# A two-layer decoder with sparse experts: scatter and gather of half 0's parcels one tile at a time, and a new order of all steps

### Which function is being tuned?

```python
x = x + L0_attn(layernorm(x))            # 16 heads of 8, causal, 16 sequences of 64
x = x + L0_xattn(layernorm(x), ctx)      # one head
x = x + L0_ffn(layernorm(x))             # sigmoid codes, top 2 of 8 experts
x = x + L1_attn(layernorm(x))            # 16 heads of 8, causal, position bias
x = x + L1_xattn(layernorm(x), ctx)      # 8 heads of 64
# L1_ffn, on h = layernorm(x):
raw_gate = softmax(h @ gate)             # 16 experts
mask = one_hot(top_k(raw_gate, 3)).sum()
g = mask * raw_gate / sum(mask * raw_gate)
hidden = relu(einsum('btd,edh->bteh', h, W1) + b1)      # 128 -> 256, each expert
expert_out = einsum('bteh,ehd->bted', hidden, W2) + b2
x = x + einsum('bte,bted->btd', g, expert_out)
```

### What does the change do?

Each `scat` step now scatters one tile (three indirect DMAs), each `gath` step gathers one tile, and `comb` handles two tiles, waiting for a semaphore of its own pair of gathers. The instructions and the bytes are the same. The order of all steps is new: half 1 runs further behind half 0. At the end of layer 1's cross-attention, half 1's softmax steps (`xexp1.4` to `xexp1.7`) now stand between and after half 0's scatter steps, where before most of them stood ahead of `rank.0`; the parcel groups are all done by `out1.5.1`, where before the last was done at `out1.11.1`; and the gathers stand between the last experts of half 1. Both versions, cut:

```diff
 ORDER = """
-... scores.0.0 v.0.0 split0 ck1.0.1 exp.0.0 scores.0.4 v.0.1 scores.0.1
+... scores.0.0 qk0.1 rms0.1 cv0.1 scores.0.1 exp.0.0 v.0.1 ck0.0 weights.0.0 scores.0.2
...
-enc.1 s2c.1 gates.0.0 up0.0.0 mul0.0.0 up0.0.1 down0.0.0 mul0.0.1 route.0.1
+values.0.7 gates.0.0 up0.0.0 estat.1.1 stats.1.1 mul0.0.0 up0.0.1 enorm.1.1
...
-turn.6.0 route.1.0 pick.1.0 xw1.6 rank.0 gates.1.0 cv1.6 xw1.7 cv1.7 xo1.5 xo1.6 scat.0 xo1.7 xp1.4
-xp1.5 wload.1.0 xp1.6 xp1.7 estat.6.1 stats.6.1 fetch.0.0 fetch.1.0 xin.0.0 enorm.6.1
+route.1.0 pick.1.0 xq1.1 rank.0 gates.1.0 ck1.3.1 xs1.4 scat.0.0 rows1.0 xexp1.4 xs1.5 scat.1.0
+xexp1.5 cv1.7 scat.2.0 xw1.4 xs1.6 xexp1.6 xo1.4 wload.0.0 xw1.5 scat.3.0 xs1.7 xexp1.7 xo1.5
+xp1.4 xw1.6 xp1.5 split1.3 xo1.6 xw1.7 xp1.6 wload.1.0 xo1.7 fetch.0.0 fetch.1.0 xin.0.0
...
-hidx.6.0 outx.5.0 outx.6.0 keep.5.0 rows1.0 hid1.12.1 out1.12.1 hid1.13.1 hid1.14.1 keep.6.0
-gath.0 out1.13.1 out1.14.1 hid1.15.1 out1.15.1 fin1.1 comb.0 fin1.0
+out1.5.1 split1.7 outx.6.0 keep.6.0 hid1.6.1 split1.8 hid1.7.1 out1.6.1 out1.7.1 split1.9 hid1.8.1
+hid1.9.1 gath.0.0 out1.8.1 gath.1.0 split1.10 split1.11 out1.9.1 split1.12 hid1.10.1 comb.0.0
+hid1.11.1 gath.2.0 out1.10.1 split1.13 hid1.12.1 out1.11.1 hid1.13.1 split1.14 out1.12.1 gath.3.0
+hid1.14.1 out1.13.1 split1.15 comb.1.0 fin1.0 hid1.15.1 out1.14.1 out1.15.1 fin1.1
 """
...
                 elif kind == "scat":
+                    t = step[1]
                     pool.wait_ge(slots_filled, 16 * len(range(0, PARCELS * P, TOK)))
                     pool.wait_ge(slots_ready, 1)
-                    for t in tiles(h):
-                        pool.wait_ge(xn_ready, normed_count(6, t))
-                        for k in range(K1):
-                            pool.indirect_dma_start(slots_x[:], by_slot(K1 * own_tile(t) + k), xn[:, t, :], None).then_inc(scattered, 16)
+                    pool.wait_ge(xn_ready, normed_count(6, t))
+                    for k in range(K1):
+                        pool.indirect_dma_start(slots_x[:], by_slot(K1 * t + k), xn[:, t, :], None).then_inc(scattered, 16)
                 elif kind == "gath":
                     for p in range(2):
                         pool.wait_ge(yb_stored[p], 16 * len(GROUPS[p::2]))
-                    for n in range(TPH * K1):
-                        pool.indirect_dma_start(yg[:, n, :], None, slots_y[:], by_slot(n)).then_inc(gathered, 16)
+                    t = step[1]
+                    for n in range(K1 * t, K1 * t + K1):
+                        pool.indirect_dma_start(yg[:, n, :], None, slots_y[:], by_slot(n)).then_inc(gathered[t // 2], 16)
...
-            def combine(h):
+            def combine(p, h):
 
-                dve.wait_ge(gathered, 16 * TPH * K1)
+                dve.wait_ge(gathered[p], 16 * 2 * K1)
                 await_read(dve, ("rows1", h))
                 for k in range(K1):
-                    for i, t in enumerate(tiles(h)):
-                        last = dve.scalar_tensor_tensor(x[:, t, :], yg[:, K1 * i + k, :], gk[:, t, k:k + 1], x[:, t, :], ALU.mult, ALU.add)
-                        if k == K1 - 1 and i % 2 == 1:
-                            last.then_inc(comb_ready, 1)
+                    for t in (2 * p, 2 * p + 1):
+                        last = dve.scalar_tensor_tensor(x[:, t, :], yg[:, K1 * t + k, :], gk[:, t, k:k + 1], x[:, t, :], ALU.mult, ALU.add)
                     if k < K1 - 1:
                         link(last)
+                last.then_inc(comb_ready, 1)
```

More of the change, by code:

```diff
@@ L71 @@
 ORDER = """
-stats.0.0 norm.0.0 stats.0.1 fills turn.0.0 fold qk0.0 norm.0.1 turn.0.1 rms0.0 qk0.1 ck1.0.0 fillv rms0.1 qkT0.0 qkT0.1 expand.0.0 expand.0.1 scores.0.0 v.0.0 split0 ck1.0.1 exp.0.0 scores.0.4 v.0.1 scores.0.1 cv0.0 ck0.0 ck1.1.0 scores.0.5 cv0.1 weights.0.0 split1.0 exp.0.4 exp.0.1 scores.0.2 values.0.0 weights.0.4 scores.0.6 weights.0.1 exp.0.5 scores.0.3 values.0.4 values.0.1 exp.0.2 weights.0.2 values.0.2 exp.0.3 weights.0.5 scores.0.7 estat.1.0 weights.0.3 exp.0.6 values.0.5 values.0.3 weights.0.6 exp.0.7 stats.1.0 ck0.1 enorm.1.0 norm.1.0 values.0.6 estat.1.1 weights.0.7 turn.1.0 values.0.7 xq0.0 ck1.2.0 stats.1.1 xs0.0 xt0.0 enorm.1.1 norm.1.1 turn.1.1 xo0.0 split1.1 xq0.1 stats.2.0 sums xs0.1 ck1.1.1 norm.2.0 xt0.1 turn.2.0 xo0.1 stats.2.1 split1.2 enc.0 norm.2.1 s2c.0 turn.2.1 route.0.0 pick.0.0 enc.1 s2c.1 gates.0.0 up0.0.0 mul0.0.0 up0.0.1 down0.0.0 mul0.0.1 route.0.1 down0.0.1 up0.0.2 up0.0.3 pick.0.1 mul0.0.2 gates.0.1 down0.0.2 mul0.0.3 up0.1.0 mul0.1.0 up0.1.1 down0.1.0 mul0.1.1 down0.0.3 down0.1.1 up0.1.2 c2s.0 up0.1.3 mul0.1.2 down0.1.2 mul0.1.3 dec.0 down0.1.3 stats.3.0 inner.3.0 stats.4.0 cv1.0 c2s.1 dec.1 cv1.4 stats.3.1 norm.4.0 ck1.2.1 turn.4.0 qk1.0 inner.3.1 stats.4.1 expand.1.0 ck1.3.0 norm.4.1 cv1.1 scores.1.0 turn.4.1 cv1.5 qk1.1 expand.1.1 exp.1.0 v.1.0 scores.1.1 v.1.1 weights.1.0 scores.1.4 cv1.2 cv1.3 scores.1.2 values.1.0 exp.1.1 weights.1.1 exp.1.4 scores.1.5 scores.1.3 exp.1.2 weights.1.4 values.1.1 weights.1.2 exp.1.5 values.1.4 scores.1.6 exp.1.3 weights.1.5 values.1.2 scores.1.7 weights.1.3 exp.1.6 values.1.5 values.1.3 weights.1.6 oT.0 exp.1.7 values.1.6 pr.0 stats.5.0 weights.1.7 ck1.3.1 values.1.7 oT.1 norm.5.0 turn.5.0 pr.1 stats.5.1 xq1.0 norm.5.1 xs1.0 turn.5.1 xs1.1 xexp1.0 xexp1.1 xq1.1 xw1.0 xs1.2 xs1.4 xexp1.2 xw1.1 xexp1.4 xo1.0 xs1.3 xs1.5 xo1.1 xexp1.3 xp1.0 xw1.2 xw1.4 xexp1.5 split1.3 xp1.1 xo1.2 xs1.6 xw1.3 xp1.2 estat.6.0 xexp1.6 xo1.3 xw1.5 xs1.7 xp1.3 stats.6.0 wload.0.0 enorm.6.0 xo1.4 norm.6.0 xexp1.7 turn.6.0 route.1.0 pick.1.0 xw1.6 rank.0 gates.1.0 cv1.6 xw1.7 cv1.7 xo1.5 xo1.6 scat.0 xo1.7 xp1.4 xp1.5 wload.1.0 xp1.6 xp1.7 estat.6.1 stats.6.1 fetch.0.0 fetch.1.0 xin.0.0 enorm.6.1 xin.1.0 norm.6.1 hidx.0.0 turn.6.1 xcut.1 hidx.1.0 fetch.2.0 outx.0.0 wload.2.0 fetch.3.0 route.1.1 pick.1.1 hid1.0.1 keep.0.0 hid1.1.1 xin.2.0 out1.0.1 gates.1.1 outx.1.0 out1.1.1 fetch.4.0 split1.4 split1.5 rows1.1 hid1.2.1 keep.1.0 wload.3.0 xin.3.0 hidx.2.0 hid1.3.1 out1.2.1 hid1.4.1 fetch.5.0 outx.2.0 split1.6 out1.3.1 hid1.5.1 out1.4.1 split1.7 out1.5.1 hidx.3.0 hid1.6.1 wload.4.0 split1.8 xin.4.0 hid1.7.1 split1.9 out1.6.1 out1.7.1 hid1.8.1 outx.3.0 hidx.4.0 hid1.9.1 keep.2.0 fetch.6.0 wload.5.0 out1.8.1 split1.10 split1.11 hid1.10.1 xin.5.0 outx.4.0 split1.12 hidx.5.0 wload.6.0 keep.3.0 out1.9.1 keep.4.0 split1.13 hid1.11.1 out1.10.1 xin.6.0 out1.11.1 split1.14 split1.15 hidx.6.0 outx.5.0 outx.6.0 keep.5.0 rows1.0 hid1.12.1 out1.12.1 hid1.13.1 hid1.14.1 keep.6.0 gath.0 out1.13.1 out1.14.1 hid1.15.1 out1.15.1 fin1.1 comb.0 fin1.0
@@ new lines @@
```

(5 more changed lines are left out.)

### What does the profiler show before the change?

The page is one execution under the profiler, slowest core; times in us unless marked ns, Lnnn a source line. Parts: engine busy times, 40 slices in busy tenths (PEclk is TensorE's granted clock), DMA queues, the critical chain, the costliest instruction groups (busy, mean ns, idle before and its releaser), DMA issues.

```text
span 317.9 us, 7337 instructions
## 1 busy us (share of the span) xinstructions
PE 272.2 (86%) x2798; PEld 203.7 (64%) x2798; DVE 190.6 (60%) x612; ACT 161.7 (51%) x298; POOL 123.1 (39%) x142
## 2 busy tenths in 40 slices
PE   1987998978899988989988994867899999999870
PEld 0773577644444553658854883457899999999760
DVE  4559999977776379799656986502263332224144
ACT  1276986645535535787646753052754354642410
POOL 2760883662000333265434262274203142114670
PEclk9999999999999999999999997557999999999995
DMA  7920280000000000000000026012276457764122
GB/s 242 418 91 2 66 294 2 3 0 3 0 0 2 1 1 0 2 2 2 2 4 2 2 62 207 10 56 72 65 217 173 143 132 195 199 179 129 51 59 74
DMA packets 17266, 25.17 MB, mean 79 GB/s; under 512 B 1552, under 2 KB 10512, under 8 KB 16912
## 3 DMA queue, kind: packets, MB, share of 16 engines
q1 hardware_dynamic: 16464, 23.12, 23.4%
q0 software_dynamic: 768, 1.57, 1.7%
HBM read 21.61 MB, written 4.85 MB: 83 GB/s over the span
## 4 chain that ended last, share of the span: by engine, by line
PE 53%; DVE 19%; issue 8%; POOL 8%; ACT 6%; DMA 4%; POOLq 0%; DVEq 0%; SPq 0%; ACTq 0%
PE banks L713 47%; POOL slots_x L682 3%; DVE sc L1302 3%; POOL yg L687 3%; DVE top L1307 3%; PE banks L892 2%; PE banks L797 2%; ACT pT L1120 1%; DVE stats L1285 1%; ACT q1T L1120 1%; DMA xg<-slots_x 1%; DVE x L1319 1%; DVE x L1418 1%; DMA yg<-slots_y,slot_i 1%; DVE kexp L1474 1%
## 5 line engine op out<-in xcount | busy, mean ns | idle before, releaser
L695 POOL TENSOR_TENSOR sc<-sc,top 128x1024 f32<-128x1024 f32 x16 | 30.4, 1907 | 30.4 <-DVE top L1307 30.4
L1591 DVE SCALAR_TENSOR_TENSOR x<-banks,rl,x 128x128 f32<-128x128 f32 x64 | 18.0, 344 | 40.2 <-PE banks L713 40.2
L642 POOL TENSOR_TENSOR w1r<-ws,zero 128x256 fp32r<-128x256 f32 x16 | 9.8, 614 | 81.6 <-DMA ws<-in_experts 50.7
L1120 ACT ACTIVATE pT<-banks 128x512 f32<-128x512 f32 (+1 forms) x42 | 22.8, 583 | 23.8 <-PE banks L713 16.2
L1120 ACT ACTIVATE hid<-banks,ws 128x512 f32<-128x512 f32 x32 | 20.8, 703 | 27.2 <-PE banks L713 27.1
L713 PE MATMUL banks<-ws,hid 128*128 128x128 f32 x256 | 30.8, 275 | 1.7 <-ACT hid L1120 1.7
L713 PEld LDWEIGHTS banks<-ws,hid 128*128 128x128 f32 x256 | 30.0, 192 | 3.1 <-issue 2.6
L713 PE MATMUL banks<-xr,w1r 128*128 128x512 f32 x96 | 25.8, 407 | 0.0
L713 PE MATMUL banks<-pack_ctx 96*64 96x256 f32 (+2 forms) x116 | 23.1, 433 | 0.0
L1302 DVE SCALAR_TENSOR_TENSOR sc<-banks,masks 128x512 f32<-128x512 f32 x32 | 20.5, 681 | 0.4 <-PE banks L713 0.3
L1307 DVE TENSOR_REDUCE top<-sc 128x16 f32<-128x1024 f32 x16 | 19.5, 1220 | 1.7
(11 more groups left out here) (217 smaller groups left out, 588.3 us busy)
## 6 DMA issues: line engine op xcount, KB each, us to landing
wx<-in_experts SPq DMA_DIRECT2D x27, 257.0 KB, 3.8
ws<-in_experts SPq DMA_DIRECT2D x16, 257.0 KB, 3.0
slots_x<-in_x SPq DMA_DIRECT2D x3, 512.0 KB, 6.2
xg<-slots_x SPq DMA_DIRECT2D x6, 256.0 KB, 3.1
slots_y<-yb SPq DMA_DIRECT2D x6, 256.0 KB, 4.1
pack_ctx<-in_ctx SPq DMA_DIRECT2D x1, 1281.0 KB, 10.4
masks<-in_masks SPq DMA_DIRECT2D x1, 1024.0 KB, 7.9
pack_f<-in_f SPq DMA_DIRECT2D x1, 1006.5 KB, 12.4
```

The costliest lines, as they stand in the source:

```text
L695: pool.tensor_tensor(s, s, bc(top[:, slot(h), :].unsqueeze(2), [P, NH, S]), ALU.subtract).then_inc(shifted, 1)
L1120: read_out(act.activation(dst, bank(name) if src is None else src, func, **kw), name)
L1591: last = dve.scalar_tensor_tensor(x[:, t, :], by_tile(bank(name))[:, i, :], rl[:, t, e:e + 1], x[:, t, :], ALU.mult, ALU.add)
```

### How long did it take before?

| quantity | value |
|---|---|
| time, median of 3 runs | 322.27 us (321.22 to 324.31) |
| profiled execution: its time / its span | 319.6 us / 317.9 us |
| TensorE busy (matmul) | 272.2 us, 86% of the span |
| VectorE, ScalarE, GpSimd busy | 190.6, 161.7, 123.1 us |
| TensorE clock granted, mean | 0.952 of full speed |
| chain that ended last, by engine | PE 53%, DVE 19%, issue 8%, POOL 8%, ACT 6%, DMA 4% |

### What was expected?

The prediction took TensorE, busy for 86% of the span, to bound the kernel. It summed 322.3 - 6 (tail) - 9 (scatter) = 307 us, the rest at zero, 8 times in 10 between 296 and 320 us.

### Did it help?

The kernel now needs 3.2% less time.

The changed kernel takes 313.72 us (median of 5 runs, 309.23 to 319.52) against 322.27 us before (5 runs, 321.22 to 325.13): ratio 0.968, 95% interval 0.962 to 0.974, faster by 3.2%. All ratios here leave out executions over 1.5% above the fastest of their kernel, in the first series the two at 318.47 and 319.52 us; with all five in, the two medians give 0.973. The profile shown here is the longest of the five, at the lowest mean clock (0.930), so its span is no measure of the gain.

A forecast was written before the change was run, and what follows sets the result against it.

The forecast's parts named there:

- The tail: After TensorE's last product: gathers and sums hide behind half 1's experts, end 3.5 us later instead of 9.4, about 6 us less.
- The scatter: From 190 to 220 us: some 17 us lost, half 1's cross-attention fills the wait, half taken back, 9 us.
- an earlier start: Before the scatter: most of half 1's cross-attention is kept for the scatter, so `rank` comes earlier; within the 9 us.
- The front: Layer 0's attention spread over the feed-forward stage: gains and losses put at zero, uncertainty some 6 us.
- The way to the other side: Half 0 alone in its attention: TensorE waits, clock falls, some 20 us lost against 15 won, 327 us; slower 0.10.

The follow-up runs named there:

- the first series: Five runs of the changed kernel against the kernel before: 313.72 us against 322.27 us, ratio 0.968.
- the two series: The changed kernel measured twice against the kernel before: 313.72 us against 322.27 us (ratio 0.968), then 310.73 us against 321.89 us (ratio 0.965).

### Why was the prediction right in its direction and 7 us too low?

**What made the kernel faster.** The main cause is the tail. Before, TensorE's last product ended at 308.5 us, and the 12 gathers, the gated sum and the store ran on until 317.9. Now the gathers stand between the last experts, and the end comes 3.5 us after the last product in place of 9.4: 5.9 us. With the new order used only from the parcels on, the kernel took 314.2 us against 321.89 (ratio 0.980, 95% interval 0.971 to 0.988). The rest comes from the order ahead of the scatter: with that part alone it took 316.94 us (ratio 0.988, interval 0.976 to 0.999). The product of the two ratios is 0.968, which is also the ratio of the whole change (313.72 for 322.27 us); as each is known to about 1%, so close an agreement is partly luck.

**The tail: right.** The prediction gave the tail about 6 us, with the end 3.5 us after TensorE. It measured 5.9 and 3.5. The parcels, finished six experts earlier by the two orders (the prediction counted ten), cost nothing: the 627 products from the first parcel to the last expert took 85.3 us before and 84.8 after.

**The scatter: right that half 1's work fills it, wrong in the size.** The prediction counted 17 us lost to TensorE's low clock around the scatter (from 190 to 220 us) and took half of it back, 9 us; the half was a guess. Two parts of this step failed. First, the time from the first scatter to the first parcel product wasn't TensorE's. It was GpSimd's issue of twelve indirect DMAs, one every 1.26 us, then 2.23 us until the last landed and about 3 us for the fetch, for which TensorE waited 2.3 us before it could go on. The Trainium skill, page "DMA: Bandwidth & Descriptors", section "Anatomy of one DMA — SWDGE (gpsimd) path", fits 2.0 us plus the bytes at 436 KB per us to a DMA issued by GpSimd. For these 64 KB that would be an estimate of 2.15 us, and the 2.23 us in the chain agree; the last gathers, of the same size, took 2.57 and 2.96 us in two of the runs. As GpSimd set the end of that stretch, TensorE's half clock in it was mostly not a loss, and between 210 and 220 us it stayed: 0.53 before and 0.51 after. Second, three scalings of half 1's softmax now stand between the scatters (the prediction had four there, but added nothing to the scatters' time for them), and this stretch grew from 19.4 to 22.3 us; TensorE waited 5.2 us for the scalings in it. With all four scalings on VectorE the scatters took 3.0 us less, but the first parcel product came only 1.0 us sooner, since TensorE was then busy with half 1's cross-attention, itself at half clock for part of it (0.50 from 200 to 210 us).

What the new order gives there is an earlier start, which the prediction named too. About 140 products of half 1 (2,035 before the scatter, now 1,894) moved behind it. With only the order ahead of the parcels new, at a clock of 0.99, TensorE was busy 7.0 us less up to the scatter, which began 7.2 us earlier, at 196.6 us. The filling worked just ahead of the scatter: of the 13.8 us before it TensorE was busy 8.5 at a clock of 0.70 in the old order, and 12.2 at 1.00 in the new. Yet its idle time over the whole part stayed 29 us, so some 3.5 us of waits came back earlier on. Of the 7.2 us the longer stretch takes back 3 to 5. In place of 9 us the new front was worth about 4: 1.2%.

**The front: put at zero with 6 us either way; it isn't steady.** The part up to the scatter took 196.6 us in one profile and 207.2 in another, with the same program up to there. In the second, TensorE's clock was at half from 50 to about 67 us, and half 0's cross-attention was 5.6 us later; the same products from 50 us up to it kept TensorE busy 12.8 us in place of 7.2. Up to the scatter it was busy 11.8 us more (179.6 against 167.8) and idle no longer, so in this pair the low clock accounts for the lateness. With fillers (26 products that nobody reads) in ten of TensorE's waits, the profile kept a clock of 1.00 up to the scatter, and all six spans lay between 307.7 and 310.5 us, where the unaltered kernel's ten lay between 306.4 and 319.5. That the low clock makes the late executions in general is likely by this, but not shown: the six ran on another chip than at least five of the ten, and leave 5 chances in 100. In one late execution 3 us lay among the experts, where TensorE waited 3.2 us for parcels' weights. The fillers did not lower the fastest time.

**The way to the other side.** The prediction named it: half 0 alone in its attention leaves TensorE waiting, and the clock falls. It happened in some executions, at 10 to 13 us in place of the 20 it was priced at. The worst of them took 321.2 us, not 327.

The sum, corrected: 322 less 6 us for the tail and about 4 for the front gives 312 us; the two series had medians of 313.72 and 310.73. The forecast was 307, and most of the difference is the 9 us of the scatter that were 4.

### What carries over to other kernels?

Cut the span at the events that every version shares (the first scatter, the first product that needs it, the last product, the end) and compare part by part: here one part of 85 us didn't move, and the two ratios of half a change each multiplied to that of the whole. Before a low clock is counted as a loss, ask which engine sets the end of that stretch. An operation put between the steps of a serial chain on one engine lengthens that chain, even where it fills another engine's wait.

### What did the runs show of the hardware?

The mean granted clock of the changed kernel, one and the same program, went from 0.929 to 0.994 in ten executions, and its span from 319.5 down to 306.4 us. With the share of time at 1.2 GHz as twice (1 - clock), that is 45 us at the low level against 4, along with 13 us of span: an estimate of about 0.3 us for each us at the low clock. (Some 3 us of the longest span are waits for weights and not the clock; the next longest, 317.8 us at 0.930, gives the same 0.3.) The Trainium skill, page "TensorE: Matmul & The Clock Gate", section "What's actually happening", calls the number of slow matmuls at a kernel's start run-variable, and puts the loss there under 1% of a typical span. The ten executions vary from run to run too, but by 4% of the span, and in two profiles of them the low clock stands in mid-kernel (50 to 67 and 170 to 180 us). With 26 products that nobody reads in ten of the waits, six spans lay within 2.8 us, where the ten without lay within 13.1, and the fastest was 1.3 us slower.

Back-to-back indirect DMAs from GpSimd, scatters of 128 rows of 512 bytes each, keep a pace of 1.26 us (0.96 us and a gap of 0.30), so that twelve take 14.2 us from the start of the first to the start of the last. With three operations of 1.05 us on GpSimd between them it was 17.2 us.
